# Layer norms inside four attention loops: moved from VectorE to ScalarE, folded for the self attention, and a new order in the top-k loop

### What is the reference?

```
def _layernorm(x, eps=1e-05):
    m = mean(x); v = var(x)
    return (x - m) / sqrt(v + eps)

x = x + L1_xattn(_layernorm(x), ctx)            # 16 heads of 8, 77 keys
x = x + L2_xattn(_layernorm(x), ctx, ctx, mask) # the same, scores + mask * -1e9
x = x + L2_ffn(_layernorm(x))                   # self attention, see below
x = x + L3_xattn(_layernorm(x), ctx, ctx)       # projections of rank 128, top 64 of the 77 scores

# L2_ffn: y = _layernorm(x) is its input and its residual
#   xn = _layernorm(y) * norm_w + norm_b        # the inner norm, a norm of a norm
#   q, k, v = projections of xn[:, :m]          # m = 128, 64, 32, 16 for the four quarters of the tokens
#   return y + projected attention(q, k, v)     # 8 heads of 16, 128 keys
```

### What does the change do?

Four things change, in these loops alone.

1. y is made by ScalarE in all four layers, as `scale * x + bias` with scale `RSTD` and bias `nmr = -MEAN * RSTD`. `normalise(s+2)` stands between the first and the second group of `probabilities(use)`. GpSimd computes `nmr` with two instructions for the 24 first columns in the opening block, and with two for the other 40 in the main block, ahead of its loop.
2. The inner norm of the self attention is folded: the variance of y0 = (x - m) / sqrt(v + eps) is v / (v + eps), so both norms together are (x - m) * `in_rstd` with `in_rstd = (v + eps * (v + eps)) ** -0.5`. VectorE makes the base for all 64 columns with two instructions in the opening block; GpSimd raises it to -0.5 (24 and 40 columns, beside `RSTD`) and makes its `in_nmr`. In the loop ScalarE makes y from x with `in_rstd` and then y0 with `RSTD`; L595, L598, L600, L606 and L570 are gone. Making y0(s+2) waits for `add_bias(s)`, which frees its buffer.
3. In the top-k layer VectorE's two selections are cut into four (`select_eight`, `replace_eight`, `select_rest`, `replace_rest`), and other work is placed between them.
4. In the top-k layer TensorE does `turn_back(end)` right after `scores(s)`, and `project_context(s+1)` after `turn_out(end)`.

The diff, cut to its core:

```
+        def offsets(pool, part, c):
+            if inner is not None:
+                pool.wait_ge(q["in_var"], 1)
+                pool.tensor_tensor(in_rstd[:, c], m.norm_tmp[:, 1, c], m.MINUS_HALF[:, c], ALU.pow)
+                pool.wait_ge(q["irstd"], part)
+                pool.tensor_tensor(in_nmr[:, c], m.MEAN[:, c], in_rstd[:, c], ALU.mult)
+                pool.wait_ge(q["in_mr"], part)
+                pool.tensor_scalar(in_nmr[:, c], in_nmr[:, c], -1.0, None, ALU.mult)
+            pool.wait_ge(m.s_norm_b, 2 * m.norms + part)
+            pool.tensor_tensor(nmr[:, c], m.MEAN[:, c], m.RSTD[:, c], ALU.mult)
+            pool.wait_ge(q["mr"], nmr_base + part)
+            pool.tensor_scalar(nmr[:, c], nmr[:, c], -1.0, None, ALU.mult)
...
                 norm_gpsimd(pool, m)
+                    offsets(pool, 1, slice(0, FIRST))
...
             norm_gpsimd_rest(pool, m)
+                offsets(pool, 2, slice(FIRST, B))
...
# ScalarE
+            def normalise(i, u):
+                if past(i, 2):
+                    act.wait_ge(q["yTps"], q.nth("yTps", i, 2))
+                if inner is None:
+                    act.activation(y[:, u, :], xi, ACT.Identity, bias=nmr[:, i], scale=m.RSTD[:, i])
+                    return
+                act.activation(y[:, u, :], xi, ACT.Identity, bias=in_nmr[:, i], scale=in_rstd[:, i])
+                if past(i, 2):
+                    act.wait_ge(q["bias"], q.nth("bias", i, 2))
+                act.activation(y0[:, u, :], xi, ACT.Identity, bias=nmr[:, i], scale=m.RSTD[:, i])
...
                     copy_scores(s, v % 2, 0)
+                if y_by_scalar and real(s + 2):
+                    normalise(s + 2, v % 2)
                 if real(use):
                     probabilities(use, (v - lag) % 2, 1)
...
# TensorE
                     scores(s, u)
+                if topk and real(end):
+                    turn_back(end, (v - lag - 1) % 2)
...
-                if real(s + 1) and context is not None:
+                if real(s + 1) and context is not None and not topk:
                     project_context(s + 1, a, h + (v + 1) // 2 - v // 2)
-                if real(end):
+                if not topk and real(end):
                     turn_back(end, (v - lag - 1) % 2)
...
                     turn_out(end, (v - lag - 1) % 2)
+                    if topk:
+                        project_context(s + 1, a, h + (v + 1) // 2 - v // 2)
```

More of the change, by code:

```diff
@@ L448, in copy_pv @@
                 act.activation(oT[:, u, :], pv_ps, ACT.Copy).then_inc(q["oT"], 1)
+            def normalise(i, u):
+                xi = m.X[:, bass.ds(i, 1), :].rearrange("p a d -> p (a d)")
+                if not isinstance(i, int):
+                    act.wait_ge(q["nmr"], nmr_base + 2)
+                elif i < FIRST:
+                    act.wait_ge(q["nmr"], nmr_base + 1)
+                if past(i, 2):
+                    act.wait_ge(q["yTps"], q.nth("yTps", i, 2))
+                if inner is None:
+                    act.activation(y[:, u, :], xi, ACT.Identity, bias=nmr[:, bass.ds(i, 1)],
+                                   scale=m.RSTD[:, bass.ds(i, 1)]).then_inc(q["y"], 1)
+                    return
+                act.wait_ge(q["in_nmr"], 1 if isinstance(i, int) and i < FIRST else 2)
+                act.activation(y[:, u, :], xi, ACT.Identity, bias=in_nmr[:, bass.ds(i, 1)],
+                               scale=in_rstd[:, bass.ds(i, 1)]).then_inc(q["y"], 1)
+                if past(i, 2):
+                    act.wait_ge(q["bias"], q.nth("bias", i, 2))
+                act.activation(y0[:, u, :], xi, ACT.Identity, bias=nmr[:, bass.ds(i, 1)],
+                               scale=m.RSTD[:, bass.ds(i, 1)]).then_inc(q["yraw"], 1)
             def copy_yT(i, u):
@@ L529, in step @@
                         spread_k(s + 1, a)
-            run_slots(act, step, 1, lag + 1, slots=slots)
+            run_slots(act, step, 2 if y_by_scalar else 1, lag + 1, slots=slots)
         @block.gpsimd
@@ L567, in step @@
                     add_bias(s, u)
-                if inner is not None and real(s + 2):
-                    pool.wait_ge(q["ivar"], q.nth("ivar", s + 2))
-                    pool.tensor_tensor(in_rstd[:, u, :], in_var[:, u, :], m.MINUS_HALF[:, 0:1], ALU.pow) \
-                        .then_inc(q["irstd"], 1)
             run_slots(pool, step, 2, 0, slots=slots)
@@ L678, in drop_rest, with replace_rest @@
                 last.then_inc(q["r2"], 1)
+            def replace_rest(i, u):
+                t3 = T[:, u, :].rearrange("p (h c) -> p h c", c=keys)
+                rest = keys - topk - 8
                 dve.wait_ge(q["r2"], q.nth("r2", i))
@@ L719, in step @@
                 end, fin = s - lag - 1, s - lag - 2
-                if topk and real(s - 1):
-                    drop_eight(s - 1, a)
+                if topk:
+                    if real(s - 1):
+                        select_eight(s - 1, a)
+                    if real(fin):
+                        residual(fin, (v - lag - 2) % 2)
+                    if real(s - 1):
+                        replace_eight(s - 1, a)
+                    if real(s):
+                        subtract_max(s, u, h, 0)
+                    if real(end):
+                        norm_heads(end, (v - lag - 1) % 2)
+                    if real(s + 1):
+                        place_v(s + 1, (v + 1) % slots)
+                    if real(s - 1):
+                        select_rest(s - 1, a)
+                    if real(fin):
+                        statistics(fin)
+                    if real(s):
+                        subtract_max(s, u, h, 1)
+                    if real(s - 1):
+                        replace_rest(s - 1, a)
+                    return
                 if real(fin):
                     residual(fin, (v - lag - 2) % 2)
-                if not topk and real(s):
+                    statistics(fin)
+                if real(s):
                     subtract_max(s, u, h, 0)
@@ L741, in step @@
                         spread_k(s + 1, a)
-                if inner is not None and real(s + 2):
-                    normalise_inner(s + 2, u)
             run_slots(dve, step, 2, lag + 2, slots=slots)
```

78 lines of the change are left out of this document (34 added, 44 removed).

### What did one profiled run look like?

The page is one execution under the profiler, slowest core; times in us unless marked ns, Lnnn a source line. Parts: engine busy times, 40 slices in busy tenths (PEclk is TensorE's granted clock), DMA queues, the critical chain, the costliest instruction groups (busy, mean ns, idle before and its releaser), DMA issues. The chain is left out here.

```text
span 4826.5 us, 84373 instructions
## 1 busy us (share of the span) xinstructions
PE 3253.8 (67%) x23496; PEld 1981.1 (41%) x23496; DVE 3560.6 (74%) x13313; ACT 2188.5 (45%) x3945; POOL 1388.4 (29%) x1176
## 2 busy tenths in 40 slices
PE   4777769998886999977777566655555555532144
PEld 1222224445665444446666444433333343321133
DVE  7999966666886565658888788688888888853348
ACT  5999963334554444434444333344444444410020
POOL 5777740001001222220000322311111111157751
PEclk9999989998998999988998899855556655555575
DMA  2000031000000000000000000000000000020026
GB/s 62 4 4 4 4 128 84 0 0 9 7 6 23 1 1 0 0 9 9 10 10 9 4 0 0 7 4 3 3 3 3 3 3 3 2 95 14 1 77 188
DMA packets 110377, 95.82 MB, mean 20 GB/s; under 512 B 64780, under 2 KB 95705, under 8 KB 107006
## 3 DMA queue, kind: packets, MB, share of 16 engines
q1 hardware_dynamic: 86654, 78.97, 5.7%
q0 software_dynamic: 14336, 10.87, 0.7%
q10 hardware_dynamic: 9216, 4.20, 0.3%
HBM read 55.57 MB, written 57.97 MB: 24 GB/s over the span
## 5 line engine op out<-in xcount | busy, mean ns | idle before, releaser
L366 PE MATMUL PS<-IDENT,a_T 128*77 128x128 f32 (+1 forms) x3584 | 630.5, 326 | 20.8 <-ACT a_xw L455 15.3
L929 ACT ACTIVATE l_H<-l_H 128x2048 f32<-128x2048 f32 (+2 forms) x256 | 597.7, 2717 | 2.9 <-POOL l_H L981 2.7
L366 PEld LDWEIGHTS PS<-IDENT,a_T 128*77 128x77 f32 (+1 forms) x3584 | 543.6, 185 | 59.2 <-issue 33.9
L981 POOL TENSOR_TENSOR l_H<-l_feat,l_text 128x4096 f32<-128x4096 f32 x64 | 450.6, 7041 | 131.2 <-PE PS L885 130.5
L474 ACT ACTIVATE a_Pr<-PS 77x512 f32<-77x512 f32 (+1 forms) x640 | 377.0, 592 | 145.6 <-PE PS L366 139.8
L885 PE MATMUL PS<-l_H,l_wide 128*32 128x512 f32 (+1 forms) x2560 | 332.5, 596 | 163.6 <-ACT l_H L929 163.5
L552 POOL TENSOR_TENSOR a_T<-a_mx,a_T 128x616 f32<-128x616 f32 x128 | 155.6, 1217 | 903.7 <-DVE a_mx L632 903.5
L1003 DVE TENSOR_TENSOR l_H<-PS,l_text 128x2048 f32<-128x2048 f32 (+1 forms) x192 | 412.0, 2147 | 2.1 <-ACT l_text L956 2.1
L404 PE MATMUL PS<-a_Wo,a_OT 128*128 128x128 f32 x384 | 111.5, 380 | 417.1 <-DVE a_vaug L704 308.6
L460 ACT ACTIVATE a_yT<-PS 128x128 f32<-128x128 f32 x192 | 53.3, 277 | 684.3 <-PE PS L321 684.3
L541 POOL TENSOR_TENSOR X<-X,a_bo 128x128 f32 (+1 forms) x192 | 87.6, 457 | 829.4 <-DVE a_y L589 829.4
(11 more groups left out here) (287 smaller groups left out, 8182.9 us busy)
## 6 DMA issues: line engine op xcount, KB each, us to landing
expert_shares<-e_zero SPq DMA_DIRECT2D x16, 1024.0 KB, 22.0
e3c_four<-expert_shares SPq DMA_DIRECT2D x64, 256.0 KB, 3.3
e3x_xin<-expert_rows SPq DMA_DIRECT2D x32, 200.0 KB, 2.5
expert_rows<-e_zero SPq DMA_DIRECT2D x6, 1024.0 KB, 8.7
a_cT<-in_ctxT SPq DMA_DIRECT2D x128, 38.5 KB, 1.8
X<-in_x SPq DMA_DIRECT2D x8, 512.0 KB, 7.2
e_w<-in_L_ffn_w SPq DMA_DIRECT2D x1, 4096.0 KB, 13.5
expert_rows<-e3r_row,e3r_rows_at POOLq DMA_INDIRECT x256, 2.1
```

Of the source, the lines that this page charges most:

```text
L366: last = pe.transpose(PS[0:keys, 4 + g % 2, j * S:(j + 1) * S], T[:, u, c:c + keys], m.IDENT[:, :])
L929: act.activation(cells, cells, ACT.Tanh).then_inc(q[f"tanh{part}"], 1)
L981: pool.tensor_tensor(H[:, a, lo * S:hi * S].rearrange("p (t f) -> p t f", f=S), bcast(feat[:, a, :], 1, hi - lo), bcast(text[:, a, lo:hi], ...
```

### What were the times without the change?

| | us |
|---|---|
| median of 3 runs | 4823.22 (4818.70 to 4835.57) |
| the profiled execution's own time | 4828.26 |
| its span in the profile | 4826.5 |
| main block of the first cross layer (L1) | 1122 to 1536 |
| masked cross layer (L2) | 2126 to 2656 |
| self attention (L2) | 2666 to 3117 |
| top-k cross layer (L3) | 3129 to 4250 |

### What was predicted before the run?

VectorE was taken to lead in the four loops. Terms -32.2, -71.9, +11.5, -85.6 and +3 sum to -175 us: 4,828.3 to 4,653, less 5 for the median, 4,648; range 4,605 to 4,715 (8 in 10).

### What happened to the run time?

Change in run time: -4.7%.

| | before | after |
|---|---|---|
| median of the runs on the same chip, us | 4828.21 (4818.70 to 4835.57, 4 runs) | 4598.81 (4596.15 to 4615.27, 4 runs) |
| the profiled execution's span, us | 4826.5 | 4594.2 |

The ratio is 0.9534, 95% interval 0.952 to 0.9549: the change makes the kernel 4.7% faster. In the gain the miss is 54 us (229 measured, 175 forecast): the forecast took 5 us off for a median of before of 4823, and with the fourth run that median is 4828.

What follows compares the result with a forecast made beforehand.

Steps and rivals of the forecast that it cites:

- Part 3: Top-k layer: 2.43 us per step saved, 1.05 lost to a new wait; 85.6 us gained, bounds 65 and 107.
- Together -2.43: Top-k step: normalisation -0.26, waits for the scores' second copy -1.33, for transposed values -0.70, ahead of residual's statistics -0.14.
- the new wait: Top-k layer: VectorE, placing the values, waits 1.05 us per step for TensorE's transpose and projection; bounds 0.7 and 1.25.
- rival A: TensorE's clock rises as the loops shorten: all of it 4,593 us, half 4,620; chance 0.17.
- Part 1: Two plain cross layers, y by ScalarE: VectorE saves 0.26 us per step, 16.1 us in each layer, 32 in both.
- Part 2: Self attention: VectorE's and ScalarE's chains level, mean step 6.82 to 5.66 us; 71.9 us gained, start costs 11.5.
- The 0.13 kept for moments at the low clock: Self attention: mean step stays 0.13 us above the clean 5.53, for slow-clock moments, giving 5.66.
- The start: Self attention's opening: GpSimd's extra powers (4.18 and 6.76 us) and eight small instructions cost +11.5 us; bounds 9 and 15.
- B: Top-k gains less: TensorE reaches the transpose of a_O late, wait 1 us longer, +62 us, 4,710; chance 0.13.
- C: Self attention bound by ScalarE behind GpSimd: y0 waits for L545, step 6.2 us, +33 us, 4,681; chance 0.15.
- D: Slower than before: TensorE's clock falls in the first cross layer and self attention, 250 us in all, 4,898; chance 0.03.
- The signs of being wrong: Self attention step above 6.2 us, top-k VectorE wait over 0.3 except at the values, or a block's clock moving over 0.05.

Runs made afterwards that it cites:

- b_res: The changed kernel with the top-k layer's residual moved behind the first 16 replacements: 4619.79 us, ratio 0.9571.
- b_r2: The changed kernel with the top-k layer's statistics and second reduction ahead of the second search for maxima: 4608.87 us, ratio 0.956.
- a_cross: The kernel of before with only the two plain cross layers changed (normalisation on ScalarE): 4795.0 us, ratio 0.9919.
- b_peold: The changed kernel with TensorE's order of before in the top-k layer, VectorE's new order kept: 4535.56 us, ratio 0.9395.
- c_y0: The changed kernel with TensorE's old top-k order, plus four buffers instead of two for y0 in the self attention: 4537.81 us, ratio 0.9407.

### Why was the prediction right or wrong?

**The step that failed** is the sizing in Part 3, "Together -2.43". Each term there but the normalisation is a wait, priced at the idle time in front of a group, averaged over the block. The mechanism was right, and the waits went, but the reordering was worth more than they are. Measured from statistics to statistics (the mean over 60 steps) a step went from 17.41 to 15.46, 1.95 us less against 1.38 forecast. The same ledger as above, averaged over these 60 steps, gives the missing 0.57. The first MAX block is 0.23 shorter and the second 0.16; the forecast had neither, and b_res and b_r2 bring them back. The three removed waits with what stands next to them gave 0.82, 1.36 and 0.19 where 0.70, 1.33 and 0.14 had been priced, 0.20 together; this share is read from the ledger and has no run of its own. The rest comes out as forecast: the new wait cost 1.05, the normalisation gave 0.25. The MAX blocks are thus 23 of the layer's 30 us.

The ledger of the layer closes with two small terms. The 60 steps gave 117 us and the last three 2 more, but the first statistics come 4.3 us later than before, where 0.3 was forecast. Part 3's lower bound of 65 us does not follow from its 1.25 us either: 62 x (2.43 - 1.25) is 73, and 68 with the 0.08 added.

The time of 4,599 lies in rival A's span, and part of the way there is A's mechanism: where the clock rose, the self attention gained 9 us and the masked layer 7 us beyond the forecast. In the top-k layer, which made up most of the miss, it was not: the clock fell, and the new wait cost 1.05, not 0.7.

**Part 1** was right in size: steps of the first cross layer 6.00 us apart against 6.03. TensorE's idle time ahead of its step fell to 0.21, as forecast (0.22), and ScalarE has its y in 0.48 us:

```profile
1308.25 0.48 ACT L491 ACTIVATE a_y<-X,a_nmr,RSTD 128x128 f32 x1
...
1311.84 0.46 PE L432 MATMUL PS<-a_Wo,a_OT 128*128 128x128 f32 x2 [0.21 <-issue]
```

In the masked layer steps went from 8.17 to 7.82 on average, where 7.9 was forecast. The ordinary step fell by the 0.26 (7.71 to 7.45); the average depends besides on how many steps are slow ones (up to 9.4 us before, 8.9 in a_cross), and those go with the low clock. In a_cross, at the clock of before, the layer gained only 6 us, less than the 16 of Part 1: its size held here with the help of the clock.

**Part 2** had the clean step right (5.53; 5.48 measured, which is VectorE's side of the estimate, 5.49) and two terms too high. The 0.13 kept for moments at the low clock was mostly not needed: mean 5.51. Before, such a moment came about every ninth step and cost 1.3 us; TensorE's clock in the 7 us around one of them is 0.57, around the step ahead of it 1.00:

```profile
2751.00:2758.00 7.00, 4.75 (x58) 3.02 (x57) 5.81 (x16) 2.58 (x6) 1.88 (x4) 1.00 0.00 0
2758.00:2765.00 7.00, 5.88 (x46) 4.04 (x42) 5.26 (x15) 2.68 (x6) 1.88 (x4) 0.57 0.00 0
```

After the change no step is above 5.87. That is 9 of the 14 us. This half of rival A came true; that the shorter step keeps the clock up is what it looks like, and was not tested by itself. The start is the other 4.6: the first statistics come 6.9 us later than before, not 11.5. GpSimd's powers were sized right (4.16 and 6.76), but the eight small instructions take 0.3 us each, start to start, not 0.5, which makes 1.6 us. The other 3 are cover that was set too low: L617, GpSimd's first job for the loop, starts 9.7 us later, and 2.8 of these are gone by the first statistics.

```profile
2637.80 6.76 POOL L225 TENSOR_TENSOR a_in_rstd<-norm_tmp,MINUS_HALF 128x40 f32<-128x40 f32 x1
2644.63 0.27 POOL L228 TENSOR_TENSOR a_in_nmr<-MEAN,a_in_rstd 128x40 f32<-128x40 f32 x1
2644.99 0.32 POOL L230 TENSOR_SCALAR a_in_nmr<-a_in_nmr 128x40 f32<-128x40 f32 x1
```

**The new wait** in Part 3 was forecast at 1.05 and cost 1.08 in the step above. What the forecast did not see is that nothing needed it: it held TensorE's new order for necessary ("`turn_back` now follows `scores` and is ready"), when VectorE's new order, which puts `norm_heads` behind the first replacements, was enough (b_peold: 0.9 us of wait left ahead of the reciprocal).

**Rivals.** B (top-k gains less) fell: no wait of that kind. C (self bound by ScalarE behind GpSimd) fell: the step is 5.48, not 6.2, and c_y0 takes the wait away without changing it. D fell: the clock rose in the self attention and stayed within 0.01 in the first cross layer. The signs of being wrong: no step over 6.2, no other wait over 0.3, and the clock moved by 0.05 in two blocks, just at the mark that was set. One thing it said would show did not: TensorE was to wait for `copy_OT` about as often as for the keys. In the self attention after, none of L409's idle time is put down to `copy_OT` (27.0 us to issue), and L435 waits for the keys 15 times, 5.8 us together.

### What carries over to other kernels?

Price a reordering by the start-to-start ledger of one whole step, not by the idle column: in this loop a dependent pair cost some 0.2 us more than the same two with an independent instruction between them, and the instruction in between was then nearly free. When two engines' orders are changed together, ask of each wait whether one of the two moves removes it already; here the second move only added one, and it cost 66 us. If a busy engine stalls once per pass of its loop, try a longer pass.

### What did the runs show of the hardware?

- The stall of 1.9 to 2.2 us in VectorE's top-k loop comes with the return to its head, not with the number of instructions: 13 returns (4 steps in a pass) 26 us, six (8 steps) 11.5, one (28 steps) 1.9. Within the long pass two stalls of 0.18 us are all that is listed in its place. Why the return costs this is open. A pass is not free of stalls whatever its order: b_res has 0.29 us once in each.
- VectorE's handover to its own next instruction: 0.23 and 0.16 us behind a MAX block, 0.20 from residual to statistics, and none of the three stands in a bracket; 0.19 from the memset to the replacements, of which 0.15 does.
- In the top-k layer TensorE's clock was lower after (0.56 against 0.59). Steps of 16.35 and 17.24 us, mixed before, became 15.04 throughout, whether the clock in a step was 0.50 or 0.61. That does not make TensorE's speed free: in every step VectorE waits for its two operations behind `a_O`, 0.48 and 0.63 us in the step above.
- Between executions of the same code the masked layer took 517 to 532 us, with a clock of 0.92 to 0.88 (ten profiles, nine of them at 521 or less).
